# A linear attention with its outputs computed one pair late, and first weights fetched a phase early

## The chip, the cores and the metric

The kernel runs on one core of a Trainium2 chip. The metric is the time of one execution on the device in microseconds (us), as the median of several runs. All work is in float32; large products are made from operands split into a high and a low part of the type fp32r (three products per block of 128 in the contraction: high x high, high x low, low x high).

## The reference

A graph network of two layers on 1250 nodes with 768 features and 40000 edges. Each layer adds up a graph convolution, a global attention and a feed-forward part. In the order of the work:

- layer 0: a layer norm; GAT with 4 heads of 512 (the "heads" phase makes its products and row maxima, the "gat1" phase its sums); linear attention with 12 heads of 64; its projection; a second GAT; a tree-shaped feed-forward part
- layer 1: a layer norm; a GCN; performer attention with 12 heads; its projection and layer norms; causal attention with 12 heads; its projection and routing; a mixture of 8 experts

The linear attention computes for each head, with x the 1250 x 768 input:

```python
q = elu(q) + 1.0;  k = elu(k) + 1.0            # q, k, v = x @ Wq, x @ Wk, x @ Wv, heads of 64
kv = einsum('nd,ne->de', k, v)                 # the state
z = 1.0 / (einsum('nd,d->n', q, k.sum(0)) + 1e-6)
out = einsum('nd,de->ne', q, kv) * z           # then a projection
```

## The kernel before, in words

Each phase is a block with a barrier on both sides: all engines enter it together, and it ends when the last of them is through, SP's waits for its transfers included. At the start of each block GpSimd clears the semaphores of the phase before the last. Tokens lie in NT = 10 tiles of TP = 125 rows; the input of an attention stays in the on-chip memory as split, transposed x (128 x 6 x 1250, high and low).

**The linear attention** (`linear_attention_phase`, L716) works on 6 pairs of heads (PAIRS) in a hardware loop. The weights of a pair (q, k and v, 128 columns each) come in one transfer of 1152 KB (`SplitWeights.load`, L171); ScalarE casts the high part in six blocks (L179), VectorE subtracts to the low part (L184). Per pair TensorE does:

1. q transposed, in three groups of 4, 4 and 2 tiles (500, 500 and 250 columns), 18 products each (L762 to L765, recorded as L149)
2. k and v for each tile, 18 products of 256 columns (L766 to L768); ScalarE takes exp, relu and v (L808 to L810), VectorE finishes k (L833)
3. the state: one product per tile (L773), evicted by VectorE under a mask (L836, L837)
4. the outputs: one product per tile (L780) into two banks in turn; VectorE divides (L841 to L843)
5. ten transposes in three groups into three banks (L786); ScalarE copies them to yT (L813)

Then the loop starts again, with ScalarE's and VectorE's split of the next weights first. GpSimd makes constants (`made`, L747 to L756), for which TensorE, ScalarE and VectorE wait at the start. SP issues in each pair up to four transfers (`moves`, L742) that bring in what the GAT phase needs, and then the next pair's weights.

**The heads' phase** (`gat1_heads_phase`, L921) stores the split h of each pair of tiles to memory, twice 500 KB per two tiles (L996), and ends with SP's wait for the last stores (L1000 to L1004). **The GCN phase** (`gcn_phase`, L2076) loads x during its aggregation (L2110) and stores each tile when it is summed (L2113). **The performer** (`performer_phase`, L2208) and **the causal attention** (`causal_attention_phase`, L2530) use `SplitWeights` too; in both, the first load stands at the start of the phase, and VectorE waits for GpSimd's constants (L2458, L2809) ahead of its first split, TensorE ahead of its first product. Between them lies `projection_norms_phase` (L3278): per tile SP stores x and z (L3308, L3310) and fetches the tile three on (L3300), 375 KB each.

Buffers are taken from one memory (`Memory`, L3126), from the bottom or the top, when a phase or `build` (L3629) asks for them.

## Time and profile before

| what | value |
|---|---|
| median of 3 runs | 4312.0 us (4310.6 to 4313.3) |
| profiled execution | 4310.4 us |
| its span | 4308.7 us |
| TensorE busy | 86% |
| VectorE, ScalarE busy | 50%, 38% |
| granted TensorE clock, mean | 0.925 |
| linear attention | 451.7 to 743.4 us |
| performer, first weight load issued | 1812.3 us |
| causal attention, first weight load issued | 2493.2 us |
| weight load of a pair, issue to landing | 5.1 to 5.3 us (median), up to 8.0 |

The span is the time between the first and the last recorded instruction; the execution has 1.7 us around it. The granted clock is a share of 2.4 GHz: 0.50 is 1.2 GHz. A transpose or a product of float32 that isn't split shows as one or two matrix instructions, each with a weight load of its own (PEld). SPq is SP's queue: its rows are transfers as they are issued.

### The profile page before, as it was taken

The numbers are of one execution on the slowest core, as the hardware profiler recorded it, in microseconds if no ns is written. First come the engines' busy times: TensorE is split into PE (matmuls) and PEld (weight loads), VectorE is DVE, ScalarE is ACT, GpSimd is POOL, SyncE is SP. The second block draws the span as 40 slices with busy tenths as digits, with TensorE's granted clock in tenths as the row PEclk, the third lists the DMA queues.
The fourth block names the chain that finished last, engine by engine and source line by source line (L and its number), as shares of the span: only waits on it lengthen the run. The fifth ranks groups of instructions, "written<-read, shape, count | busy, mean of one in ns | idle before, by whom it ended". The sixth has DMA issues, their size and how long they took to land. (4 is left out here: it accounts for less than half of the span.)

```text
span 4308.7 us, 62591 instructions
## 1 busy us (share of the span) xinstructions
PE 3691.1 (86%) x22862; PEld 3271.3 (76%) x22862; DVE 2168.8 (50%) x4457; ACT 1620.9 (38%) x3209; POOL 310.1 (7%) x226
## 2 busy tenths in 40 slices
PE   5779788789998597898988879998739999999998
PEld 2367677789998486876766856666639999999998
DVE  7799233466664754234443624444534444545443
ACT  8442223266664532033333224344213333333332
POOL 1034000100000000100000000000040000000000
PEclk9989898899999787999998889999859999999999
DMA  3033211222220100200000310000444444444442
GB/s 126 1 132 131 96 46 36 104 65 82 95 78 20 59 37 26 96 12 22 11 0 0 115 51 12 12 12 1 122 111 146 151 153 143 160 154 154 159 150 87
DMA packets 114920, 341.28 MB, mean 79 GB/s; under 512 B 39752, under 2 KB 65121, under 8 KB 99326
## 3 DMA queue, kind: packets, MB, share of 16 engines
q1 hardware_dynamic: 104602, 322.39, 21.4%
q0 software_dynamic: 10080, 15.58, 2.1%
q8 instruction: 167, 2.74, 0.3%
q14 instruction: 71, 0.57, 0.0%
HBM read 271.80 MB, written 69.80 MB: 79 GB/s over the span
## 5 line engine op out<-in xcount | busy, mean ns | idle before, releaser
L149 PE MATMUL psC<-experts_xT_hi,experts_fc_hi 128*128 128x312 f32 x1152 | 358.5, 311 | 25.6 <-DVE experts_xT_lo L3094 14.5
L149 PE MATMUL psC<-experts_xT_lo,experts_fc_hi 128*128 128x312 f32 x1152 | 357.2, 310 | 0.0
L149 PE MATMUL psC<-experts_xT_hi,experts_fc_lo 128*128 128x312 f32 x1152 | 356.6, 310 | 0.0
L3065 DVE TENSOR_TENSOR experts_pr_lo<-experts_raw,experts_pr_hi 128x1536 fp32r<-128x1536 f32 x96 | 168.8, 1758 | 265.5 <-ACT experts_pr_hi L3018 265.5
L3018 ACT CAST experts_pr_hi<-experts_raw 128x1536 fp32r<-128x1536 f32 x96 | 142.0, 1479 | 298.1 <-PE psB L149 298.1
L149 PEld LDWEIGHTS psC<-experts_xT_hi,experts_fc_hi 128*128 128x128 f32 x1152 | 220.6, 192 | 28.7 <-DVE experts_xT_lo L3094 16.1
L3024 ACT ACTIVATE experts_h<-psC 128x312 f32<-128x312 f32 x192 | 82.9, 432 | 406.8 <-PE psC L149 406.7
L149 PEld LDWEIGHTS psC<-experts_xT_hi,experts_fc_lo 128*128 128x128 f32 x1152 | 221.3, 192 | 0.0
L149 PEld LDWEIGHTS psC<-experts_xT_lo,experts_fc_hi 128*128 128x128 f32 x1152 | 220.6, 192 | 0.0
L3065 DVE TENSOR_TENSOR experts_fc_lo<-experts_raw,experts_fc_hi 128x1536 fp32r<-128x1536 f32 x96 | 168.7, 1757 | 49.3 <-ACT experts_fc_hi L3015 45.7
L149 PE MATMUL psA<-gat_e_hi,gat_h_hi 125*128 125x250 f32 x600 | 168.4, 281 | 25.5 <-DVE gat_e_lo L1600 25.5
L149 PE MATMUL psA<-experts_hT_hi,experts_pr_hi 128*128 128x312 f32 x576 | 177.0, 307 | 0.0
L149 PE MATMUL psA<-experts_hT_lo,experts_pr_hi 128*128 128x312 f32 x576 | 176.0, 306 | 0.0
L149 PE MATMUL psA<-experts_hT_hi,experts_pr_lo 128*128 128x312 f32 x576 | 175.9, 305 | 0.0
L149 PE MATMUL psB<-experts_hT_lo,experts_pr_hi 128*128 128x312 f32 x576 | 175.7, 305 | 0.0
L149 PE MATMUL psB<-experts_hT_hi,experts_pr_lo 128*128 128x312 f32 x576 | 175.4, 305 | 0.0
L149 PE MATMUL psB<-experts_hT_hi,experts_pr_hi 128*128 128x312 f32 x576 | 175.3, 304 | 0.0
L149 PE MATMUL psA<-gat_e_lo,gat_h_hi 125*128 125x250 f32 x600 | 168.4, 281 | 0.0
L149 PE MATMUL psA<-gat_e_hi,gat_h_lo 125*128 125x250 f32 x600 | 167.8, 280 | 0.0
L3080 DVE CAST experts_hT_hi<-experts_h 128x624 fp32r<-128x624 f32 x96 | 46.5, 485 | 225.7 <-ACT experts_h L3024 225.7
L3015 ACT CAST experts_fc_hi<-experts_raw 128x1536 fp32r<-128x1536 f32 x96 | 141.5, 1474 | 22.1 <-SPq L2923 18.4
L149 PE MATMUL psC<-xT_hi,causal_w_hi 128*128 128x500 f32 (+1 forms) x324 | 125.5, 387 | 23.8 <-DVE causal_w_lo L184 17.5
(584 smaller groups left out, 10820.0 us busy)
## 6 DMA issues: line engine op xcount, KB each, us to landing
experts_raw<-in_experts SPq DMA_DIRECT2D x96, 1536.0 KB, 6.6
gat_at<-AT_saved SPq DMA_DIRECT2D x20, 610.4 KB
h_hi_saved<-heads_h_hi SPq DMA_DIRECT2D x20, 500.0 KB
h_lo_saved<-heads_h_lo SPq DMA_DIRECT2D x20, 500.0 KB
gat_h_hi<-h_hi_saved SPq DMA_DIRECT2D x16, 625.0 KB
gat_h_lo<-h_lo_saved SPq DMA_DIRECT2D x16, 625.0 KB
x<-in_x SPq DMA_DIRECT2D x20, 375.0 KB
xbuf<-adj_zeros SPq DMA_DIRECT2D x24, 312.0 KB
```

Source lines behind the costliest of these rows:

```text
L149: mm = pe.matmul(out, a[k][x], b[k][y], start=(first and k == 0 and m == 0), stop=(last and k == n - 1 and m == 2))
L3015: act.copy(fc[0][:, (c + n) % 2, :, :], fc_raw(c + n)).then_inc(fc_hi_ready, 1)
L3018: act.copy(pr[0][:, (c + n) % 2, :, :], pr_raw(c + n)).then_inc(pr_hi_ready, 1)
L3024: work.give(act.activation(h[:, c % 2, b, :], work.bank(u)[:, 0:CAP], ACT.Gelu), u)
L3065: dve.tensor_tensor(out, full, high.bitcast(F32), ALU.subtract).then_inc(ready, 1)
L3080: dve.tensor_copy(hT[0][:, s, :, :], h[:, s, :, :]).then_inc(h_hi_ready, 1)
```

## The change

Three things:

- **The linear attention** is unrolled over its pairs. The output product of pair i-1's tile t stands behind the products of pair i's k and v tile t, its transposes behind tiles 5 and 9 and ahead of the last state product; the last pair's stand at the end. The weights are split in two parts with buffers and semaphores of their own: q's (128 columns) at tiles 5 and 6 of the pair before, k's and v's (256 columns) behind its last tile. There are two buffers of transposed q; the q groups share two banks, the three groups of transposes one.
- **The first pair's weights** of the linear, the performer and the causal attention go to a buffer that is taken ahead of the phase before (`first_pair`), and SP loads them there: in the heads at head 2, tile 4; in the GCN behind the loads of x, with a wait ahead of the stores; in the projection at tile 4.
- **The waits for GpSimd's constants** in the linear attention: TensorE's is gone, ScalarE's and VectorE's stand behind the split of the first weights. In the two other attentions they stay where they were.

```diff
 class SplitWeights:
-    def __init__(self, f, source, width):
-        self.source = source
-        self.raw = f.sb("w_raw", [128, KC, width])
+    def __init__(self, f, source, width, raw=None):
+        self.source, self.there = source, raw is not None
+        self.raw = raw if self.there else f.sb("w_raw", [128, KC, width])
...
+    def load_all(self, sp):
+        if self.there:
+            sp.sem_inc(self.loaded, 16)
+        else:
+            self.load(sp, 0)
+        with sp.Fori(1, PAIRS) as i:
+            self.load(sp, i)
...
-def linear_attention_phase(p, yT, moves=()):
+def linear_attention_phase(p, yT, raw, moves=()):
...
-        wide = f.ring("wide", [0, 1, 2], ["act"] * 6)
+        wide = f.ring("wide", [0, 1], ["act"] * 3)
+        turned = f.ring("turned", [2], ["act"] * 3)
...
         def _(sp):
-            w.load(sp, 0)
             for i in range(1, PAIRS):
+                sp.wait_ge(wkv_lo, i * KC)
+                sp.dma_start(raw[:], p.d["qkv0"][i, :, :].rearrange("p (k n) -> p k n", k=KC)).then_inc(w_loaded, 16)
                 for to, source in moves[(i - 1) * 4:i * 4]:
                     sp.dma_start(to, source).then_inc(moved, 16)
-                w.load(sp, i)
...
         def _(pe):
-            pe.wait_ge(made, 6)
-            with pe.Fori(0, PAIRS) as i:
+            def output(i, t):
+                out.acquire(pe, i, t)
+                if t == 0:
+                    pe.wait_ge(q_ready, i * 3 + 3)
+                    acc.await_emptied(pe, i, 0)
+                pe.matmul(out.bank(t)[0:TP, 0:130], qT[:, i % 2, tile_cols(t)], state[:, 0:130],
+                          start=True, stop=True).then_inc(out.filled, 1)
+
+            def turn(i, g):
+                t0, n = GROUPS[g]
+                out.await_emptied(pe, i, t0 + n - 1)
+                turned.acquire(pe, i, g)
+                for j in range(n):
+                    mm = pe.transpose(turned.bank(g)[:, tile_cols(j)], y[:, t0 + j, :], p.ident[0:TP, 0:TP])
+                mm.then_inc(turned.filled, 1)
...
                 for t in range(NT):
                     kv.acquire(pe, i, t)
...
+                    if i:
+                        output(i - 1, t)
+                        if t in (5, 9):
+                            turn(i - 1, t // 9)
                 acc.acquire(pe, i, 0)
                 for t in range(NT):
+                    if i and t == NT - 1:
+                        turn(i - 1, 2)
                     pe.wait_ge(k_ready, i * NT + t + 1)
...
+            for t in range(NT):
+                output(PAIRS - 1, t)
+            for g in range(3):
+                turn(PAIRS - 1, g)
...
         def _(act):
...
                     kv.give(act.copy(v1[:, t, 0:128], kv.bank(t)[0:TP, 128:256]), t)
+                    if i and t in (6, 9):
+                        copy_out(i - 1, t // 3 - 2)
+                    if t == QT and i + 1 < PAIRS:
+                        high(i + 1, wq, slice(0, 128), wq_hi)
+                if i + 1 < PAIRS:
+                    high(i + 1, wkv, slice(128, 384), wkv_hi)
+                if i:
+                    copy_out(i - 1, 2)
...
         def _(dve):
...
                     dve.scalar_tensor_tensor(k[:, t, :], k_exp[:, t % 4, :], 1.0, k_relu[:, t % 4, :],
                                              ALU.min, ALU.add).then_inc(k_ready, 1)
+                    if i:
+                        result(i - 1, t)
+                    if t == QT + 1 and i + 1 < PAIRS:
+                        low(i + 1, wq, slice(0, 128), wq_hi, wq_lo)
...
+                if i + 1 < PAIRS:
+                    low(i + 1, wkv, slice(128, 384), wkv_hi, wkv_lo)
...
 # gat1_heads_phase, SP, ahead of the stores of tile t
+                    if i == 2 and t == 4:
+                        for to, source in moves:
+                            sp.dma_start(to, source).then_inc(moved, 16)
...
 # gcn_phase, SP, between the loads of x and the stores
+            for to, source in moves:
+                sp.dma_start(to, source).then_inc(moved, 16)
+            sp.wait_ge(moved, 16 * len(moves))
...
 # projection_norms_phase, SP, ahead of the stores of tile t
+                if t == 4:
+                    for to, source in moves:
+                        sp.dma_start(to, source).then_inc(moved, 16)
...
 # build
+        def first_pair(to, name):
+            return [(to[:], d[name][0, :, :].rearrange("p (k n) -> p k n", k=KC))]
```

`output`, `turn`, `copy_out`, `high`, `low` and `result` hold the instructions of the old loop (`result` is L840 to L846), with the pair as an argument.

## Rows read from the trace of the kernel before

**Rows 1.** The page, part 1: busy time, share, instructions of each engine.

```profile
PE 3691.1 (86%) x22862; PEld 3271.3 (76%) x22862; DVE 2168.8 (50%) x4457; ACT 1620.9 (38%) x3209; POOL 310.1 (7%) x226
```

**Rows 2.** Waits, 451 to 748 us: total, times, longest.

```profile
PEld psA L149 <- DVE lin_w_lo L184: 35.5, 6, 18.4
```

**Rows 3.** Timeline, first pair boundary: start, duration, instruction [idle before, releaser].

```profile
492.18 2.40 PE L773 MATMUL psB<-lin_v,lin_k 125*128 125x130 f32 x20
...
495.03 0.52 PEld L780 LDWEIGHTS psC<-lin_state,lin_qT 128*125 128x125 f32 x4 [0.64 <-DVE lin_state L837]
...
501.13 2.29 PE L786 MATMUL psA<-ident,lin_y 125*128 125x125 f32 x10
...
503.99 1.28 ACT L179 ACT_TABLE_LOAD   x1
...
506.44 0.78 PE L149 MATMUL psA<-xT_hi,lin_w_hi 128*128 128x500 f32 x1 [3.03 <-DVE lin_w_lo L184]
...
511.15 0.39 PE L149 MATMUL psA<-xT_hi,lin_w_lo 128*128 128x500 f32 x1
```

**Rows 4.** Windows, linear attention: us, busy (instructions) per engine, clock, DMA share, GB/s.

```profile
463.40:495.00 31.60, 31.18 (x243) 30.02 (x241) 5.06 (x15) 8.83 (x36) 0.00 (x0) 1.00 0.18 70
501.00:506.40 5.40, 2.42 (x12) 2.03 (x11) 1.47 (x6) 3.82 (x7) 0.00 (x0) 0.50 0.00 0
506.40:511.40 5.00, 4.96 (x13) 4.02 (x14) 2.33 (x5) 1.46 (x4) 0.00 (x0) 0.53 0.33 90
...
506.40:554.60 48.20, 43.17 (x284) 39.14 (x284) 13.72 (x52) 14.12 (x47) 0.00 (x0) 0.89 0.20 78
```

**Rows 5.** Timeline, projection behind the performer: six transposes' weight loads.

```profile
2471.69 0.63 PEld L3326 LDWEIGHTS psC<-ident,proj_xn 125*128 125x128 f32 x6 [0.55 <-DVE proj_xn L3380]
```

**Rows 6.** Timeline, start of the linear attention.

```profile
451.72 0.35 SPq L174 DMA_DIRECT2D lin_w_raw<-in_qkv  x1
...
455.41 0.09 POOL L755 MEMSET lin_same_head<- 64x1 f32 x1
...
458.19 0.78 PE L149 MATMUL psA<-xT_hi,lin_w_hi 128*128 128x500 f32 x1 [18.10 <-DVE lin_w_lo L184]
```

**Rows 7.** Timeline, ScalarE at the end of the linear attention.

```profile
742.56 0.84 ACT L813 COPY yT<-psA 128x500 f32 x2 [0.26 <-PE psA L786]
```

**Rows 8.** Timeline, VectorE's last instruction of the heads' phase.

```profile
440.18 0.28 DVE L1142 COPY heads_rT<-psB 20x125 f32<-20x125 f32 x1 [0.53 <-PE psB L1035]
```

**Rows 9.** Windows of the heads' phase, and one of the GCN.

```profile
352.00:360.00 8.00, 8.00 (x41) 6.63 (x40) 4.49 (x8) 0.00 (x0) 0.00 (x0) 1.00 0.71 263
385.00:396.00 11.00, 11.00 (x49) 8.79 (x48) 10.89 (x18) 2.15 (x5) 5.60 (x3) 1.00 0.34 121
440.00:448.00 8.00, 0.09 (x1) 0.00 (x0) 0.28 (x1) 0.00 (x0) 0.00 (x0) 0.50 0.34 121
...
1790.00:1792.00 2.00, 2.00 (x13) 2.00 (x12) 1.28 (x2) 0.00 (x0) 0.00 (x0) 1.00 0.00 0
```

**Rows 10.** Timeline, start of the performer.

```profile
1812.30 0.37 SPq L174 DMA_DIRECT2D perf_w_raw<-in_qkv  x1
...
1814.59 0.24 POOL L2266 MEMSET perf_half_norm<- 64x1 f32 x2
...
1821.62 0.76 PE L149 MATMUL psA<-xT_hi,perf_w_hi 128*128 128x500 f32 x1 [17.00 <-DVE perf_w_lo L184]
```

**Rows 11.** Window and timeline, end of the projection, start of the causal attention.

```profile
2475.00:2480.00 5.00, 0.00 (x0) 0.00 (x0) 4.70 (x13) 0.20 (x1) 0.00 (x0) 0.72 0.32 129
...
2479.58 0.25 SPq L3310 DMA_DIRECT2D z_saved<-proj_z  x1
2493.21 0.36 SPq L174 DMA_DIRECT2D causal_w_raw<-in_qkv  x1
...
2496.23 0.29 POOL L2598 TENSOR_SCALAR_AFFINE_SELECT causal_mask<-causal_mask 125x125 f32<-125x125 f32 x1 [0.16 <-POOL causal_mask L2596]
2499.69 0.76 PE L149 MATMUL psC<-xT_hi,causal_w_hi 128*128 128x500 f32 x1 [17.52 <-DVE causal_w_lo L184]
```

More of the change, by code:

```diff
@@ L762, in _ @@
+            for i in range(PAIRS):
                 for g, (t0, n) in enumerate(GROUPS):
                     wide.acquire(pe, i, g)
-                    w.product(pe, i, wide.bank(g)[:, 0:n * TP], w.cols(0, 128), p.xs(t0, n), first_use=(g == 0)
-                              ).then_inc(wide.filled, 1)
+                    x = p.xs(t0, n)
+                    for c in range(KC):
+                        if g == 0:
+                            pe.wait_ge(wq_lo, i * KC + c + 1)
+                        mm = split_product(pe, wide.bank(g)[:, 0:n * TP], [[w[:, c, :] for w in wq]], [x(c)],
+                                           first=(c == 0), last=(c == KC - 1))
+                    mm.then_inc(wide.filled, 1)
@@ L766, in _ @@
                 for t in range(NT):
                     kv.acquire(pe, i, t)
-                    w.product(pe, i, kv.bank(t)[0:TP, 0:256], p.xs(t), w.cols(128, 384)).then_inc(kv.filled, 1)
+                    x = p.xs(t)
+                    for c in range(KC):
+                        if t == 0:
+                            pe.wait_ge(wkv_lo, i * KC + c + 1)
+                        mm = split_product(pe, kv.bank(t)[0:TP, 0:256], [x(c)], [[w[:, c, :] for w in wkv]],
+                                           first=(c == 0), last=(c == KC - 1))
@@ L789, in _, with high, copy_out @@
+            for g in range(3):
+                turn(PAIRS - 1, g)
         @block.scalar
         def _(act):
+            def high(i, parts, cols, ready):
+                act.wait_ge(w_loaded, i * 16)
+                for c in range(KC):
+                    act.copy(parts[0][:, c, :], raw[:, c, cols]).then_inc(ready, 1)
+            def copy_out(i, g):
+                t0, n = GROUPS[g]
+                turned.await_filled(act, i, g)
+                turned.give(act.copy(yT[:, i, tile_cols(t0, n)], turned.bank(g)[:, 0:n * TP]), g)
@@ L818, in _, with low, result @@
             step = Chain(dve, dve_step)
+            def low(i, parts, cols, hi, ready):
+                for c in range(KC):
+                    dve.wait_ge(hi, i * KC + c + 1)
+                    dve.tensor_tensor(parts[1][:, c, :], raw[:, c, cols], parts[0][:, c, :].bitcast(F32),
+                                      ALU.subtract).then_inc(ready, 1)
+            def result(i, t):
+                out.await_filled(dve, i, t)
+                step(dve.tensor_scalar(den[:, t, :], out.bank(t)[0:TP, 128:130], 1e-6, None, ALU.add))
+                step(dve.reciprocal(rden[:, t, :], den[:, t, :]))
+                out.give(dve.tensor_tensor(
+                    y[:, t, :].rearrange("p (h e) -> p h e", h=2),
+                    out.bank(t)[0:TP, 0:128].rearrange("p (h e) -> p h e", h=2),
+                    rden[:, t, :].unsqueeze(2).to_broadcast([TP, 2, DH]), ALU.mult), t)
             acc.open(dve, "dve")
             out.open(dve, "dve")
+            low(0, wq, slice(0, 128), wq_hi, wq_lo)
+            low(0, wkv, slice(128, 384), wkv_hi, wkv_lo)
             dve.wait_ge(made, 6)
-            with dve.Fori(0, PAIRS) as i:
-                step.restart()
-                w.low(dve, i)
+            for i in range(PAIRS):
                 for g, (t0, n) in enumerate(GROUPS):
@@ L999, in _ @@
             send_rows(GH - 1)
+            sp.wait_ge(moved, 16 * len(moves))
             for k in range(2):
@@ L2256, in _ @@
             sp.dma_start(pT[:], p.d["perf_proj"]).then_inc(p_in, 16)
-            with sp.Fori(0, PAIRS) as i:
-                w.load(sp, i)
+            w.load_all(sp)
         @block.gpsimd
@@ L2590, in _ @@
         def _(sp):
-            for i in range(PAIRS):
-                w.load(sp, i)
+            w.load_all(sp)
         @block.gpsimd
```

106 lines of the change are left out of this document (50 added, 56 removed).

## The prediction

> **What bounds the kernel now.** I read the page first: TensorE is busy for 86% of the span and no other engine for more than half [rows 1], so the kernel is a string of phases, each behind a barrier, in most of which TensorE sets the time. What the change can win lies in the places where TensorE stands still. Four phases are touched, and I read the waits of the linear attention, then its clock by windows, then the timeline of one pair boundary, then the timeline at the start of each attention and the transfers in the phase ahead of it.
>
> In the waits of the linear attention (about 451 to 743 us), the weight loads of the q products wait six times, 35.5 us in all, for the low half of the weights [rows 2]. Only one of the six is the start of the phase (18.4 us, most of it the end of the phase before), so each of the five pair boundaries has some 3.4 us there. That is the last link only. The timeline of one boundary shows the rest [rows 3]: the state product of pair 0 ends at 494.58 (492.18 + 2.40), then come the state's eviction, ten outputs in pairs of banks, ten transposes, ScalarE's copies, its table load (1.28 us), the split of the next weights, and the first q product at 506.44. That is 11.9 us in which TensorE does little. The clock falls inside it: granted 1.00 (2.4 GHz) to 495, 0.50 (1.2 GHz) from 501 to 506.4 with the engine less than half busy, and 0.53 for the first 5 us of the next pair [rows 4]. The restart is slow for it: 11 products of 500 columns take 4.71 us (506.44 to 511.15), 0.43 each, where they later start every 0.228 us, so 2.2 us are lost. The boundary repeats: a pair takes 48.2 us from 506.4 to 554.6.
>
> **The change, part by part.**
>
> *Five pair boundaries.* The wait for the outputs, the transposes and the split goes: 11.9 + 2.2 = 14.1 us. The outputs and transposes themselves stay TensorE's work. An output is two passes; four weight loads take 0.52 us in a row, 0.13 each [rows 3], so 20 passes are 2.6 us. (Bounds: 0.11 from the step between loads, 0.147 from the step between their products, 2.2 to 2.9 us.) A transpose at the full clock: six loads in 0.63 us, 0.105 each [rows 5], so ten are 1.05 us; at half clock they took 2.29 for ten, the upper bound. Net 14.1 - 2.6 - 1.05 = 10.4 us per boundary (9.0 to 11.0), five times 52.0 us, pair time 37.8 us.
>
> What might be late next? VectorE has 13.7 us of work in a pair and ScalarE 14.1 [rows 4], against 37.8 us; per tile of k and v (2.4 us with its output) VectorE does one k step of 0.29 and an output's three chained steps, about 1.0 in all. Tile 6 has the six low parts of q on top (0.25 to 0.3 each, about 1.6 us): a sum of 2.6, 0.2 over the tile, taken by the two output banks. The next q weights are split at tiles 5 and 6, ten microseconds early; the k and v part is split under the next q products (36 of 0.228 us and 18 of half that, 10.2 us), ScalarE 2 us and VectorE 2.5 us of it. There is one bank for the transposes; the third group is asked for ahead of the last state product, 2.1 us after the second was made, and ScalarE's copy of 0.58 and the last output are done some 1.0 us before. So I put nothing there. The ring of the q products is down to two banks, but a bank is needed again 8.2 us after it was begun (36 products) and free after 5.5 (18 products and two passes of ScalarE of 0.6). SP now puts the pair's weights ahead of the room's transfers and waits first for the split of the pair before; they land in 5 us and are needed 20 us later: nothing.
>
> *Start of the linear attention.* Now: SP issues the load at 451.72, GpSimd's constants are made at 455.5, the first product starts at 458.19 [rows 6]. After: the data is there, and TensorE and the split no longer wait for the constants. One copy and one subtraction of 128 columns each: about 0.3 each with their semaphores, 0.7 to 1.2 us (the upper end is the way with 384 columns before). The product starts at 452.6, a gain of 5.6 us; if a table load (1.28 us) stands ahead of the first copy, 4.3.
>
> *End of the linear attention.* The last pair's outputs stay as they are, but its three groups of transposes now share one bank: the second waits for ScalarE's copy of the first, the third for the second. Before, the copies ended at 743.40 (742.56 + 0.84) [rows 7]; I count 4 transposes at half clock (1.05 with the way out), a copy (0.58), 2 transposes (0.65), a copy (0.37) and the semaphores after 742.30: 745.2. Cost 1.8 us.
>
> *The load put into the heads' phase.* Here the transfers set the end. VectorE and TensorE are done at 440.5 [rows 8], yet the next phase begins at 451.7, and up to 448 the transfers run at 0.34 of the engines and 121 GB/s, as at 385 to 396 [rows 9]. The queue has no slack from 373 on, where the load is put. A load of 128 rows, 1536 KB in all, in 352 to 360 raised the rate to 263 GB/s, at a share of 0.71: 142 x 8 = 1.14 MB of its 1.57 MB came on top of the stores, 0.43 MB took their place, 3.5 us. For 1152 KB that is 2.7 us: the phase ends 2.7 us later. Bounds: 0, if the end has slack that I don't see, and 9.7 us (1.18 MB at 121 GB/s), if the load takes the stores' whole rate.
>
> The Trainium skill has a rule on this, in "DMA: Bandwidth & Descriptors", section "Why a DMA increments its semaphore by 16 and not by 1": a copy is spread over the largest number of engines up to 16 that divides its slowest dimension, so stores of 125 rows run on 5 engines and a load of 128 rows on 16. The share of 0.34 beside the stores agrees with 5 of 16. By the rule each of the five takes a sixteenth of the load, 72 KB, and the cost worked out from it is an estimate of 3.0 us; the sum by that would be 0.6 us more over both phases.
>
> *Start of the performer.* The load is issued at 1812.3 and the product starts at 1821.62. VectorE's split and TensorE both wait for GpSimd's constants, made at 1814.83 (1814.59 + 0.24) [rows 10]. So what is late next is those: 1814.9 + 0.55 + 0.07 = 1815.5. Gain 6.1 us, not the 8 that the load took. In the phase before, the transfers stand still at 1790 (share 0.00) [rows 9], two tiles ahead of its end, so what the load and the wait for it hold up there is caught up: 0 (at worst 2.7).
>
> *Start of the causal attention.* The same: issue at 2493.21, product at 2499.69, constants ready at 2496.52 (2496.23 + 0.29) [rows 11], which VectorE's split waits for. The product would start at 2497.2: gain 2.4 us (5.2 without the constants). Ahead of it, however, the last store is issued at 2479.58, and the phase ends 13.6 us later; the transfers run at 129 GB/s and a share of 0.32 all the while [rows 11]. The load put in at tile 4 costs there what it costs in the heads: 2.7 us (0 to 9.2). This part as a whole loses 0.3 us.
>
> **Sum.** -52.0 - 5.6 + 1.8 + 2.7 - 6.1 - 2.4 + 2.7 = -58.9 us. The profiled execution took 4310.4 us (span 4308.7 and 1.7 around it); it would take 4251.5. The median of the runs is 1.6 us above it, so the forecast is 4253 us, 1.4% less.
>
> **Rivals.**
> 1. *The restart stays slow.* The clock falls at the boundary all the same, and 2.2 us are lost five times: 4253 + 11 = 4264. For it: the boundary is made of short products and transposes. Against: the state products and the first outputs ran at a granted 1.00, and so did the transposes of rows 5 between products. In the Trainium skill, "TensorE: Matmul & The Clock Gate", Part 4, transposes don't count as a busy engine for the clock; by that rule they would pull it down here. No more than four stand in a row, about 0.4 us. 12%; I count here too an insertion that costs 0.2 us more per tile (50 of them, 10 us).
> 2. *The loads cost their full size* where the stores set the end: +7.0 and +6.5 us, 4267. Against it the rate of 263 GB/s in rows 9. 6%.
> 3. *The loads cost nothing*, the two ends having slack: -5.4, so 4248; with a boundary at 11.0 us, 4245. 9%.
> 4. *The starts don't move*: something else in the phase's opening holds the first product (a table load, the clearing of semaphores). 5.6 + 6.1 + 2.4 = 14.1 back: 4267. That is the case in which the change doesn't do what it says. 3%.
> 5. *Slower:* the clock is granted at 0.50 through the tiles of k and v with outputs among them, as it is in the tail of each pair now. A pair of 37.8 us would take about 34 more, +170 us for five, 4423. It decides from two pairs at half clock on (58.9 / 34 = 1.7). Against it: 463 to 495 at 1.00 with products only, and ten outputs are 2.6 of 37.8 us. 2%.
>
> **Numbers.** Forecast 68%, and its own range is 4247 to 4260. Rivals 12, 6, 9, 3 and 2%. The range for 8 in 10 takes in the forecast, most of rivals 1 and 3 and the bounds of the starts: 4246 to 4266. About 0.2% (8.6 us) is what a measurement tells from no change. Faster: all but rival 5 and an unknown, 97%; same 1%; slower 2%.
>
> **What would show it.** In the changed profile: the first q products of pairs 1 to 5 start every 37.8 us, with a granted clock near 1.00 and no wait of more than 0.3 us at the boundary; if the step is 40 with a slow restart, rival 1. The first SP issue of the linear attention is 2.7 us later against its heads' start than before, and the causal attention's against its projection's. Products start 0.9 us after the linear attention's first possible moment, some 4 us after it in the performer and the causal attention, released by GpSimd's constants. The forecast is wrong if a new wait of TensorE for lin_y or for the copies of the transposes shows up in the tiles, or if either store-bound phase grows by more than 5 us.

## The result and the profile after

The changed kernel took 4245.82 us (median of 4 runs, 4236.78 to 4248.03); the kernel before took 4312.65 beside it (4 runs, 4310.61 to 4314.13). The ratio is 0.9841, with a 95% interval of 0.9824 to 0.9858. Timed again in two later sittings (each with the kernel before run beside it, on a chip of its own) the changed kernel took 4255.0 (5 runs, 4245.36 to 4256.73) and 4252.25 (5 runs, 4246.37 to 4254.60), 0.9854 and 0.986 of the kernel before in the same sittings. All 14 runs have a median of 4249.4. The forecast was 4253 with a range of 4246 to 4266, so the first median lies 7 us below it and just under the range. The profiled execution is the fastest of all 14: 4236.78 us, span 4235.0, against 4310.4 and 4308.7 before, so 73.6 us less, where the medians differ by 66.8.

First the page of the changed kernel (parts 1 and 2), the answer to [rows 1]:

```profile
PE 3654.6 (86%) x22862; PEld 3246.2 (77%) x22862; DVE 2171.4 (51%) x4493; ACT 1616.1 (38%) x3240; POOL 309.6 (7%) x226
...
PEclk9989899899997879999996899999869999999999
```

TensorE is busy for the same share of a shorter span, on the same 22862 instructions. Then the waits of the linear attention (451 to 690 us: total, times, longest), where [rows 2] had 35.5 us in six waits for the low half of the weights:

```profile
PE psA L149 <- DVE lin_wq_lo L876: 14.9, 1, 14.9
```

One wait for the weights is left, that of the phase's start. Three windows, in pairs 1, 2 and 5, answer to [rows 4] (us, then busy time and instructions of PE, PEld, DVE, ACT and POOL, granted clock, DMA share, GB/s):

```profile
491.00:528.00 37.00, 37.00 (x285) 35.57 (x284) 13.38 (x56) 13.02 (x53) 0.00 (x0) 1.00 0.21 75
528.00:565.00 37.00, 37.00 (x286) 35.61 (x285) 13.49 (x57) 13.09 (x52) 0.00 (x0) 1.00 0.26 102
...
639.00:676.00 37.00, 37.00 (x286) 35.60 (x285) 12.26 (x52) 11.89 (x46) 0.00 (x0) 1.00 0.01 2
```

TensorE is busy without a gap and its granted clock stays at 1.00 (2.4 GHz) over five pairs with their fifty outputs and fifty transposes. SyncE's loads of the pairs' weights give the step: they are issued at 459.55, 495.39, 532.50, 569.57 and 606.64, so 37.1 us apart once the first pair is through. Before, the five steps were 48.3, 48.2, 48.0, 47.6 and 48.0. The timeline of the first boundary answers to [rows 3]:

```profile
490.56 2.40 PE L815 MATMUL psB<-lin_v,lin_k 125*128 125x130 f32 x20
492.71 0.47 PE L149 MATMUL psA<-xT_hi,lin_wq_hi 128*128 128x500 f32 x1
493.02 0.39 PE L149 MATMUL psA<-xT_lo,lin_wq_hi 128*128 128x500 f32 x1
493.25 0.39 PE L149 MATMUL psA<-xT_hi,lin_wq_lo 128*128 128x500 f32 x1
```

The q products start as the last state product ends (0.25 us ahead of the end of its row, 490.56 + 2.40), and their next ones follow 0.23 us apart; the restart at 0.43 is gone. New waits of TensorE for `lin_y` and for the copies of the transposes do show in this phase, but only behind the last pair's products, from 678.9 us on.

The next table cuts the two profiled executions at the same landmarks. "To the memset" means GpSimd's first memset of the next phase, which marks the phase's opening.

| stage | before | after | difference | forecast |
|---|---|---|---|---|
| heads' phase to the linear attention's memset | 207.02 | 210.45 | +3.4 | +2.7 |
| from there to its first product | 4.50 | -1.05 | -5.5 | -5.6 |
| first product to the projection's first issue | 285.65 | 233.67 | -52.0 | -50.2 |
| memset to the performer's first product | 8.33 | 2.27 | -6.1 | -6.1 |
| projection to the causal attention's memset | 106.03 | 111.16 | +5.1 | +2.7 |
| from there to its first product | 4.56 | 2.12 | -2.4 | -2.4 |
| tree, layer norm and GCN, to the performer's memset | 220.63 | 219.13 | -1.5 | 0 |
| routing | 179.13 | 171.37 | -7.8 | 0 |
| projection and both GAT layers | 694.81 | 692.57 | -2.2 | 0 |
| all the rest | | | -4.7 | 0 |

The six places that the forecast priced come to -57.5 us, against -58.9 forecast. The other 16.2 us stand in stages whose instructions nobody touched, except for the load in the GCN. So the question for the experiments was twofold: is the second part an effect of the change or scatter, and is each of the six sizes what it seems in one pair of traces?

### The profile page after: what moved, and what is told of

It reads as the page before. It is cut to its first block and busy times, and to the rows that moved or that the text cites. A ratio compares the mean times of both kernels' runs of the same rounds, so it can differ in the third digit from the quotient of the medians.

```text
span 4235.0 us, 62145 instructions
## 1 busy us (share of the span) xinstructions
PE 3654.6 (86%) x22862; PEld 3246.2 (77%) x22862; DVE 2171.4 (51%) x4493; ACT 1616.1 (38%) x3240; POOL 309.6 (7%) x226
## 5 line engine op out<-in xcount | busy, mean ns | idle before, releaser
L3139 DVE TENSOR_TENSOR experts_fc_lo<-experts_raw,experts_fc_hi 128x1536 fp32r<-128x1536 f32 x96 | 168.7, 1758 | 50.2 <-ACT experts_fc_hi L3089 41.7
L421 DVE TENSOR_SCALAR adj_of_key<-adj_iota,adj_key 125x500 bf16<-125x500 int16 x416 | 119.4, 347 | 51.8 <-DVEq L412 30.4
```

The lines of the kernel that those rows point to most:

```text
L421: dve.tensor_scalar(of_key[:, b, k, :], iota[:, c * BK:(c + 1) * BK], key[:, bass.ds(group * EG + k, 1)], None, ALU.is_equal).then_inc(one ...
L3139: dve.tensor_tensor(out, full, high.bitcast(F32), ALU.subtract).then_inc(ready, 1)
```

## The experiments

### Each half alone, and both kernels again

`e1_lin_alone`: the new order in the linear attention, with all three first loads inside their phases.

```diff
-            for i in range(1, PAIRS):
-                sp.wait_ge(wkv_lo, i * KC)
+            for i in range(PAIRS):
+                if i:
+                    sp.wait_ge(wkv_lo, i * KC)
```

> The new order inside the linear attention with its split weights and single bank for transposes; the first weights of all three attentions are loaded inside their own phases, as before. Theory A (the changed places give what the two traces show of them, the rest of the gain is where TensorE's granted clock falls in phases that nobody touched, and that moves with every kernel): the stretch from the first product of the linear attention to the first issue of the projection behind it is 233 to 236 us (285.65 before, 233.67 in the changed kernel), so -50 to -52 us there, heads' phase, GCN's start, norms and causal start as before within 0.5; the total is -52 us give or take 8 for the untouched phases. Theory B (the new order also makes later phases faster, by another placement in memory or by code): -52 there and another -7 to -15 in the phases from the GCN to the first expert, total -60 to -67.

4259.39 us (4248.75 to 4264.72, 5 runs) against 4311.75 before (23 runs), ratio 0.9868 [0.9849, 0.9888], so -52.4. The stretch from the first product to the projection is 233.88 us, as in the changed kernel, and the total is theory A's. Three places that were to be as before within 0.5 us were not: the heads' phase took 216.62 and not 207.02, the performer's start 6.19 and not 8.33, the projection 106.72 and not 106.03. Of the later stages, the routing (170.55) and the causal attention (537.4, before 541.5) came out shorter here, and projection and GAT layers longer (697.9, before 694.8).

`e2_loads_alone`: the loads ahead with the old loop.

```diff
-            w.load(sp, 0)
+            sp.sem_inc(w.loaded, 16)
```

> The three first loads are made ahead, the linear attention keeps its old loop (it waits for GpSimd's constants before its first product). From the places in the two traces: heads' phase +3.5, start of the linear attention -2 to -3 (its first product then waits for the constants, made 3.8 us after the start, instead of for the load), start of the performer -5.8, norms +4.9, start of the causal attention -2.2: sum -1.6 to -2.6 us. Theory A: -2 us give or take 8, the rest being clock in untouched phases. Theory B (the loads ahead change the later phases, for instance by what they leave on the queues): the routing behind the causal attention is 171 us as in the changed kernel and not 179 as before, total -10 to -15.

4307.78 us (12 runs), ratio 0.9989 [0.9977, 1.0001]: -4, hardly told from nothing. The heads' phase took 216.0, 9.0 more than in the first trace of the kernel before, where 3.5 was expected. The start of the linear attention missed its expectation too. It took 4.45 us from the memset to the first product, as before (4.50), and not 2 to 3 less. Its timeline shows why:

```profile
464.69 0.09 POOL L762 MEMSET lin_same_head<- 64x1 f32 x1
464.96 1.28 ACT L186 ACT_TABLE_LOAD   x1 [27.19 <-POOL lin_same_head L762]
466.25 2.58 ACT L186 CAST lin_w_hi<-lin_w_raw 128x384 fp32r<-128x384 f32 x6
466.79 2.90 DVE L191 TENSOR_TENSOR lin_w_lo<-lin_w_raw,lin_w_hi 128x384 fp32r<-128x384 f32 x6 [19.21 <-ACT lin_w_hi L186]
467.41 0.79 PE L149 MATMUL psA<-xT_hi,lin_w_hi 128*128 128x500 f32 x1 [20.19 <-DVE lin_w_lo L191]
```

ScalarE waits for GpSimd's constants and then loads its table, and all that took as long as the load of the weights had. In `e1_lin_alone`, where the wait for the constants is gone but the load is not, it was 3.85. So either alone gives 0.05 or 0.65 us, and both together 5.5: two waits of equal length stood side by side there. In [rows 6] the constants come at 455.5 and the product 2.7 us later, which is the table load, the copy and the subtraction; in the changed kernel no table load stands there. The routing behind it took 174.28, which is neither theory's number, and by the next runs says nothing.

`e3_after_again` and `e4_before_again` are the two kernels, unaltered.

> The changed kernel once more, unaltered, for the spread of its untouched phases. Theory A: the changed places repeat within 0.5 us (heads' phase 208.5, linear attention 233.7 from the first product, performer's start 4.3, norms 109.0, causal start 4.3), while the routing (171.4 us) and the others may come out at another length, up to 8 us more, as the granted clock falls at other places; the time lies between 4237 and 4248. Theory B: all phases repeat within 0.5 us, the routing at 171.4.

> The kernel before once more, unaltered, for the same purpose. Theory A: its phases outside the changed places come out at lengths that differ by several us from the first trace (routing 171 to 180 us, first expert 162 to 165, proj0 to GCN's end 1063 to 1068), the time within 3 us of 4312. Theory B: they repeat within 0.5 us (179.1, 164.7, 1067.7).

4255.0 us (5 runs, ratio 0.9854 [0.9836, 0.9872]) and 4312.7 us (12 runs, ratio 0.9996 [0.9985, 1.0007]). Theory B, that all repeats within 0.5 us, is out. Theory A holds in kind, with more scatter than it said: the changed kernel's 4255.0 lies above its 4237 to 4248, and the changed places repeat within 1.1 us and not 0.5 (in `e3_after_again` 210.02, -1.05, 232.59, 2.27, 111.40, 2.12). The 1.1 us of the linear attention lie at its end: from the last pair's first state product to the projection it is 14.5 us in the first trace, at a mean granted clock of 0.77, and 13.3 in this one, at 0.93. Also in this one, projection and GAT layers took 700.13 and not 692.57, and the routing 175.05. In `e4_before_again` the heads' phase took 213.18 and not 207.02, and the routing 174.26. The third execution of the changed kernel settles the routing.

> The changed kernel a third time, as the reference of this sitting. By the sum of the changed places over all traces so far (linear attention -52.8, its start -5.5, heads' load +2, GCN -1.5, performer's start -4.9, projection +4.3, causal start -2.4: -61 us on 4311) its median is 4246 to 4255; nothing in its changed places differs by more than 1 us from the two traces of it. A median under 4243 or over 4258 would say that a term is missing.

`e9_after_third` took 4252.25 us (5 runs), ratio 0.986 [0.9838, 0.9882], in the middle of what its sum said; its changed places are within 1.5 us of the other two. In its routing the same instructions took 179.2 us, as long as in the kernel before. Three windows of the routing in the first execution of the changed kernel, from 30 us behind its first issue (columns as above):

```profile
3008.00:3038.00 30.00, 30.00 (x187) 29.83 (x186) 20.94 (x48) 7.63 (x15) 3.71 (x4) 1.00 0.49 92
3038.00:3068.00 30.00, 26.51 (x173) 26.10 (x172) 19.72 (x47) 7.64 (x16) 3.35 (x4) 1.00 0.82 246
3068.00:3098.00 30.00, 26.61 (x170) 26.12 (x170) 17.59 (x76) 5.72 (x11) 7.96 (x8) 0.87 0.36 65
```

and the same in the third:

```profile
3013.00:3043.00 30.00, 30.00 (x188) 29.79 (x187) 20.95 (x48) 7.63 (x15) 3.71 (x4) 1.00 0.51 92
3043.00:3073.00 30.00, 25.76 (x169) 25.38 (x167) 19.39 (x46) 7.45 (x16) 3.35 (x4) 1.00 0.81 249
3073.00:3103.00 30.00, 28.59 (x156) 28.43 (x157) 16.58 (x70) 3.79 (x9) 4.23 (x4) 0.74 0.24 38
```

In the third stretch one execution has a granted clock of 0.87 and the other of 0.74, with 170 products done against 156. Over all 14 traces of the study the routing took 169.3 to 179.2 us, whichever kernel it stood in, projection and GAT layers 692.6 to 700.1, the performer 563.7 to 570.9, the causal attention 536.9 to 543.3. What the change seemed to win there is scatter, and the profiled execution had drawn the short side of most of it. The three executions of the changed kernel come from three sittings, so their traces alone don't tell scatter between executions from a difference between chips; that the runs of one kernel in one sitting spread over 31 us (4296.61 to 4327.53, the kernel before) shows that there is scatter on one chip too. What sets it stays open.

### Which part of the boundary gives what

`e5_outputs_moved` keeps the outputs among the next pair's products, and splits all of the next weights at the pair's end.

```diff
-                    if t == QT and i + 1 < PAIRS:
-                        high(i + 1, wq, slice(0, 128), wq_hi)
                 if i + 1 < PAIRS:
+                    high(i + 1, wq, slice(0, 128), wq_hi)
```

> The changed kernel, with the whole of the next pair's weights split at the pair's end (ScalarE after the last tile of k and v, VectorE after the state) instead of the part for q at tiles 5 and 6. What is read is the stretch from the first product of the linear attention to the first issue of the projection behind it: 285.6 before, 233 in the changed kernel. Theory A (nearly all of the gain is that outputs and transposes leave the boundary; early splitting only saves the last link): a boundary stops TensorE for VectorE's two state instructions and the first low part, 1.0 to 1.5 us each, the stretch is 238 to 241 us and the clock stays at 1.00. Theory B (the wait at the boundary also brings the clock down, as before): 2.2 us more per boundary, 249 to 252 us.

4257.76 us (4 runs), ratio 0.9867 [0.9844, 0.9891]. The stretch took 238.97 us, 5.6 more than the changed kernel (mean of five traces: 233.3), 1.1 per boundary. Theory A holds. The wait in its timeline is the one expected, behind VectorE's state instructions (0.74 us from the last state product to the q product at each boundary), and the products go on at full speed:

```profile
501.42 0.29 DVE L905 TENSOR_TENSOR lin_state<-psB,lin_same_head 128x128 f32<-128x128 f32 x1 [1.31 <-PE psB L815]
501.63 0.15 DVE L906 TENSOR_TENSOR lin_state<-psB,lin_same_head 128x2 f32<-128x2 f32 x1
501.70 1.29 DVE L875 TENSOR_TENSOR lin_wq_lo<-lin_w_raw,lin_wq_hi 128x128 fp32r<-128x128 f32 x6
502.12 0.47 PE L149 MATMUL psA<-xT_hi,lin_wq_hi 128*128 128x500 f32 x1 [0.74 <-DVE lin_wq_lo L875]
```

`e6_split_early` does the other half: outputs and transposes at their pair's end, on three banks, and the q weights split at tiles 5 and 6.

```diff
-                    if i:
-                        output(i - 1, t)
-                        if t in (5, 9):
-                            turn(i - 1, t // 9)
...
+                for t in range(NT):
+                    output(i, t)
+                for g in range(3):
+                    turn(i, g)
```

> The changed kernel, with each pair's outputs and transposes back at the pair's own end on three banks, as before, and the next pair's q weights still split at tiles 5 and 6. Same stretch. Theory A: the q product follows the last transpose (503.4 in rows 3) and not the split (506.44): 3.0 us less per boundary, and the slow restart stays, since TensorE does little from 495 to 503 either way: 285.6 - 15 = 270 us (268 to 272). Theory B (the wait for the weights was the cost, as the list of waits reads with 35.5 us for six): 285.6 - 17 to - 26, so 259 to 268 us.

4279.52 us (4 runs), ratio 0.9929 [0.9905, 0.9954]. The stretch took 267.21, 18.4 less than the 285.65 before, 3.7 per boundary: just past theory A's end (268), and inside the upper end of theory B's range. Theory A had the split's 3.0 us right: from the last state product's end to the q product the five boundaries take 9.3, 9.1, 9.0, 9.0 and 9.0 us, where they took 11.9 to 12.0. Of the slow restart it is right in part. The first boundary restarts quickly:

```profile
505.87 2.29 PE L783 MATMUL psA<-ident,lin_y 125*128 125x125 f32 x10
507.82 0.77 PE L149 MATMUL psA<-xT_hi,lin_wq_hi 128*128 128x500 f32 x1
508.38 0.51 PE L149 MATMUL psA<-xT_lo,lin_wq_hi 128*128 128x500 f32 x1
508.73 0.39 PE L149 MATMUL psA<-xT_hi,lin_wq_lo 128*128 128x500 f32 x1
```

The ten transposes are still at half clock, but from the third product on the step is 0.23. At each later boundary the restart is slower. Windows of 5 us behind the first and the fifth boundary show it in the granted clock (before, the window in [rows 4] had 0.53, and the fifth boundary 0.66):

```profile
507.80:512.80 5.00, 5.00 (x22) 4.21 (x21) 1.01 (x4) 1.05 (x3) 0.00 (x0) 0.92 0.58 208
683.40:688.40 5.00, 5.00 (x19) 4.09 (x18) 1.03 (x4) 0.85 (x2) 0.00 (x0) 0.73 0.00 0
```

Eleven steps from the first q product take 2.97, 3.32, 3.54, 3.70 and 3.82 us at the five boundaries; in the kernel before they took 4.70, 4.53, 4.15, 4.51 and 4.15, and at the full clock (the changed kernel) they take 2.6. So the slow restart costs 1.8 us a boundary before, 0.9 here and nothing in the changed kernel. Why it grows from boundary to boundary here is not shown.

Outputs moved alone gave 46.7 us (285.65 - 238.97), the early split alone 18.4, and both 52.3. They overlap by 12.8 us: each takes away part of the same stop of 12 us (outputs moved leaves 0.7 of it, the early split 9.0) and part or all of the same slow restart.

### What a load costs where the stores set the end

`e7_loads_thrice` makes the load three times in the heads' phase and three times in the projection.

```diff
-                if t == 4:
+                if t in (1, 4, 7):
+                    sp.wait_ge(moved, 16 * (t // 3))
```

> The changed kernel, with the load ahead made three times instead of once into the same tile, in the heads' phase (heads 1, 2 and 3, tile 4) and in the projection (tiles 1, 4 and 7); the two more are useless work. Theory A (each load takes its share of the store-bound transfers, 2.7 us by the forecast, 3.7 by the mean of the traces): projection to the first memset of the causal attention 111.1 + 5.4 to 7.4 = 116.5 to 118.5 us, heads' phase the same on top of its scatter of 207 to 217, total +11 to +15 us on the changed kernel. Theory B (the ends have slack, the longer phases of the changed kernel are scatter): 111 us and no more than +2 in all.

4267.01 us (4 runs), ratio 0.9893 [0.9872, 0.9915], +17.6 on the changed kernel's 14-run median: theory A, and 2.6 us past its end of +15; the places below add up to some 11. The projection stage took 118.97 us, 6.9 more than the mean of 112.1 that six traces with one load have (110.9 to 114.3), 3.4 per load, from one trace. The heads' phase took 220.86, more than in any other trace, but its whole length varies by 9 us among traces with one load, so a cost per load has to be read from a part of it.

The part that counts is from the last store of a high part ahead of the load, the twelfth, to the phase's end. In the kernel before and in the changed one:

```profile
367.80 1.33 SPq L996 DMA_DIRECT2D h_hi_saved<-heads_h_hi  x1
453.69 0.21 POOL L749 MEMSET lin_same_head<- 128x132 f32 x1 [19.34 <-issue]
```

```profile
368.76 1.35 SPq L1068 DMA_DIRECT2D h_hi_saved<-heads_h_hi  x1
374.13 3.54 SPq L1064 DMA_DIRECT2D lin_w_raw<-in_qkv  x1
457.61 0.21 POOL L760 MEMSET lin_same_head<- 128x132 f32 x1 [21.78 <-issue]
```

That is 85.9 us without the load and 88.9 with it. Over all traces it is 85.8 to 88.6 in the five without a load behind that store (mean 86.8), 88.4 to 89.7 in the eight with one (mean 89.0) and 91.3 in `e7_loads_thrice`, with two: 2.2 us per load. Most of the phase's scatter lies ahead of that store, which is issued 121.1 to 129.3 us into the phase (`e7_loads_thrice` left out).

`e10_no_causal_load` puts the causal attention's load back inside its phase.

```diff
-        projection_norms_phase(p, yT, p.x_saved, out, z_saved, moves=first_pair(pair_raw, "qkv2"))
+        projection_norms_phase(p, yT, p.x_saved, out, z_saved, moves=())
```

> The changed kernel with the causal attention's first load back inside its own phase. Theory A (the load costs 3 to 4.3 us where stores run and gives 2.4 back): projection to the first memset of the causal attention 106 to 109.5 us in place of 111 to 114, its first product 4.5 us after the memset in place of 2.1, in all -1 to -2 us on the changed kernel. Theory B (the load ahead pays): +1 us or more.

4250.42 us (5 runs) beside 4252.25 for the changed kernel in the same sitting, -1.8, as theory A has it, though the runs alone could not tell that from nothing. The stages can: 108.13 to the memset and 4.31 to the first product, against 111.29 and 2.12 in `e9_after_third`, so 1.0 less in sum. Over all traces the projection stage took 108.0 us without the load (seven traces, 105.8 to 110.1) and 112.1 with it (six, 110.9 to 114.3). The load ahead costs 4.1 us there and gives 2.4 back at the causal attention's start. The cost stands between two of SP's stores, the fifth and the sixth of x. Before and after:

```profile
2441.62 0.37 SPq L3308 DMA_DIRECT2D out<-proj_x  x1
2451.18 0.34 SPq L3308 DMA_DIRECT2D out<-proj_x  x1
```

```profile
2377.70 0.39 SPq L3384 DMA_DIRECT2D causal_w_raw<-in_qkv  x1
2378.13 0.32 SPq L3387 DMA_DIRECT2D out<-proj_x  x1
2391.57 0.34 SPq L3387 DMA_DIRECT2D out<-proj_x  x1
```

These are 9.6 and 13.4 us; over the same thirteen traces 9.3 to 10.0 without the load (mean 9.7) and 12.8 to 14.7 with it (mean 13.7).

### A better version

`e8_best` issues the linear attention's load at the start of the heads' phase, issues the causal attention's load in the performer, moves the waits for the constants behind the first products, and gives the last pair's transposes three banks.

```diff
-                    if i == 2 and t == 4:
+                    if i == 0 and t == 0:
...
 # performer, SP
             w.load_all(sp)
+            sp.wait_ge(w.lo_ready, PAIRS * KC)
+            for to, source in moves:
+                sp.dma_start(to, source).then_inc(moved, 16)
...
 # performer, PE; VectorE and the causal attention in the same way
-            pe.wait_ge(made, 4)
-            pe.wait_ge(p_in, 16)
             for u, blocks in pieces:
                 piece(0, u, blocks)
+            pe.wait_ge(made, 4)
+            pe.wait_ge(p_in, 16)
...
-            for g in range(3):
-                turn(PAIRS - 1, g)
+            turn(PAIRS - 1, 0)
+            for g in range(1, 3):
+                turn(PAIRS - 1, g, wide, g - 1)
```

> The changed kernel, with the linear attention's load at the very start of the heads' phase, the causal attention's load issued in the performer (into the performer's own raw tile, after its last split), the waits for GpSimd's constants in the performer and the causal attention behind the first products, and the last pair's transposes on three banks. Theory A (loads cost where stores run, starts wait for constants): projection 111.1 to 107.4 us (-3.7), performer's first product 1.5 to 2 us earlier, the causal attention's 2 to 2.6 us earlier, tail of the linear attention -1 to -1.5, heads' phase -2.7 under its scatter: -11 to -13 us on the changed kernel, a median of 4236 to 4242. Theory B (the starts have another limit behind the constants, the loads cost nothing): -2 to -4, 4244 to 4250.

> The kernel with the load at the start of the heads' phase, the causal load in the performer, the constants' waits moved and the tail on three banks, once more beside the changed kernel: 11 to 14 us under it, as the places of its first trace add up (tail -2.3, performer's start -2.4, causal start -2.9, projection -3 to -4.3, heads 0 to -2.7).

> The same kernel with the linear attention's load back at head 2, tile 4, of the heads' phase. Theory A (it takes 2.7 to 3.2 us of the stores' transfers there): heads' phase 2.7 to 3.2 us longer than the kernel with the early load, in the time +2 to +3 us under a scatter of 4. Theory B (a load of all engines costs the same wherever it stands, as the stores' queue runs from 260 us on): within 1 us.

| kernel | time, us | ratio to before | heads' phase | tail and pairs | projection | performer, causal start |
|---|---|---|---|---|---|---|
| changed (`e9_after_third`) | 4252.25 | 0.986 [0.9838, 0.9882] | 210.36 | 234.08 | 111.29 | 2.27, 2.12 |
| `e8_best` | 4234.66 | 0.9828 [0.9808, 0.9848] | 209.97 | 230.78 | 109.84 | -0.11, -0.81 |
| `e11_best_again` | 4231.14 | 0.9816 [0.9794, 0.9838] | 210.13 | 231.69 | 110.09 | -0.12, -0.80 |
| `e12_best_late_load` | 4236.52 | 0.9826 [0.9802, 0.9849] | 210.22 | 232.08 | 105.79 | -0.11, -0.80 |

`e8_best` and `e11_best_again` are the same kernel. Both came out lower than expected: `e8_best` at 4234.66 where 4236 to 4242 was said (its two starts gave 2.4 and 2.9 us, more than expected, its projection 1.3 in place of 3.7), and `e11_best_again` 21 us under the changed kernel beside it where 11 to 14 was said. It is faster than both kernels: the slowest of the five runs of `e11_best_again` (4233.85) is 12.5 us under the fastest of the five of the changed kernel beside it (4246.37). The medians differ by 21 us there, where the places add up to 11 by the means of all traces: the linear attention's end 1.8, the performer's start 2.4, the causal start 2.9, the projection 4.1. The other 10 us are no effect that I can name. The performer took 563.67 us in that trace and 568.79 in the changed kernel's, the routing 175.26 and 179.23, and both vary so in other traces. The timeline shows the performer's start, with the product ahead of GpSimd's memset:

```profile
1752.52 2.90 DVE L191 TENSOR_TENSOR perf_w_lo<-perf_w_raw,perf_w_hi 128x384 fp32r<-128x384 f32 x6 [6.77 <-ACT perf_w_hi L186]
1753.23 0.76 PE L149 MATMUL psA<-xT_hi,perf_w_hi 128*128 128x500 f32 x1 [8.20 <-DVE perf_w_lo L191]
1753.34 1.20 POOL L2348 MEMSET perf_v<- 125x1320 f32 x1 [42.86 <-remote]
```

Where the load stands in the heads' phase made no difference: 209.97 and 210.13 early, 210.22 late. The runs of that kernel (4223.96 to 4242.61) can't tell it from the other two. Theory B of `e12_best_late_load` holds as far as the stage's length shows, and the stores say the same: with the early load the twelfth store is issued at 124.1 us into the phase, with the late one at 121.8, and the 2.3 us are paid behind it instead (85.8 and 86.0 against 88.4). So the load costs the same at either place.

## Why the number missed, and which terms held

*The step that failed* is the term for the stages that nobody touched, which the sum put at nothing and the range gave no room. They came out 16.2 us shorter in the profiled execution. The experiments show 14.7 of them to be scatter and leave the GCN's 1.5 open (the paragraph on the untouched phases below). The other terms were each off by less, and in both directions.

*The boundaries* were priced at -10.4 us each; the first full pair step went from 48.2 to 37.1, -11.1, and the mean of steps 2 to 5 from 47.9 to 37.1, -10.9. The term that was mis-sized most is the output. I took 0.13 us a pass, and the bound of 0.11 from the step between loads was right. The timeline of one tile shows it, two output passes among products 0.118 apart:

```profile
509.65 0.28 PE L149 MATMUL psB<-lin_wkv_lo,xT_hi 128*125 128x256 f32 x1
509.77 0.28 PE L149 MATMUL psB<-lin_wkv_hi,xT_lo 128*125 128x256 f32 x1
509.89 0.39 PE L776 MATMUL psC<-lin_state,lin_qT 128*125 128x130 f32 x2
510.03 0.36 PE L149 MATMUL psB<-lin_wkv_hi,xT_hi 128*125 128x256 f32 x1
510.23 0.28 PE L149 MATMUL psB<-lin_wkv_lo,xT_hi 128*125 128x256 f32 x1
```

From 507.70 to 510.03 a tile of k and v with its output takes 2.33 us, and 18 products of 0.118 are 2.12, so an output costs 0.21 to 0.22, ten of them 2.2 and not 2.6. Two other terms were off and nearly cancel: the q product now starts 0.25 us ahead of the end of the state product's row, so 12.1 us of stop went and not 11.9, and the slow restart, priced at 2.2 from the first boundary, cost 1.8 in the mean of five. The ten transposes took the 1.05 priced. (The bounds of the boundary are 8.9 and 10.85 by the forecast's own terms, not 9.0 and 11.0.) The part as a whole: -52.0 in the first pair of traces, -52.6 by the means of three traces before (285.9) and five after (233.3), where -50.2 was forecast with the tail.

*The tail*: the state products of the last pair start 12.4 us ahead of the projection's first issue before (731.47 to 743.84) and 14.5 after (675.74 to 690.23), +2.1 for the +1.8 forecast. Five traces with the changed kernel's tail and loads have 13.3 to 14.8, mean 14.1, so +1.7. On three banks it is 11.6 in `e8_best` (675.35 to 686.91), 12.9 and 12.6 in the two others. The waits are those forecast, for ScalarE's copies:

```profile
686.19 0.58 ACT L833 COPY yT<-psA 128x500 f32<-128x500 f32 x1 [7.65 <-PE psA L784]
686.91 1.07 PE L784 MATMUL psA<-ident,lin_y 125*128 125x125 f32 x4 [0.76 <-ACT yT L833]
688.74 0.65 PE L784 MATMUL psA<-ident,lin_y 125*128 125x125 f32 x2 [0.76 <-ACT yT L833]
```

*The starts* came out as priced: -5.5, -6.1 and -2.4. Performer and causal attention are released by GpSimd's constants, as the forecast said and `e8_best` confirmed by moving that wait (in the performer together with the one for `perf_pT`). Only the performer's start is also a matter of which trace one reads: the load took 8.33 us there in the first trace of before and 6.87 and 6.19 in two others, so the mean gain is 4.9.

*The loads beside the stores* were priced at +2.7 each. In the projection it is +4.1 by thirteen traces and 3.4 by the tripled load. That term was mis-sized: its cost was read off a window of another phase, with the rate of 263 GB/s in [rows 9]. In the heads' phase the +3.4 of the first pair of traces is no measurement: without the load three traces took 207.0 to 216.6 us, with one load ten took 210.0 to 219.0, and both means are 212.3. Counted from the twelfth store it is +2.2, near the 2.7 forecast. The estimate of 3.0 us, worked out from the number of engines in the Trainium skill, "DMA: Bandwidth & Descriptors", section "Why a DMA increments its semaphore by 16 and not by 1", lies between the 2.2 of the heads' phase and the 4.1 of the projection; no run here tells it from my 2.7.

*The untouched phases* were put at nothing: they came out 14.7 us shorter in the profiled execution, and 1.5 more in the GCN. The repeats of both kernels show the 14.7 to be scatter. For the GCN the 1.5 us look like an effect at first: the stage took 220.6 in three traces without the load and 218.9 to 219.2 in nine of eleven with it. The windows of its first products, in the kernel before and then in the changed one, show where they are:

```profile
1684.00:1690.00 6.00, 6.00 (x27) 6.00 (x27) 3.69 (x8) 3.26 (x7) 0.00 (x0) 0.72 0.00 0
```

```profile
1627.50:1633.50 6.00, 6.00 (x35) 6.00 (x36) 3.63 (x8) 3.26 (x7) 0.00 (x0) 1.00 0.00 1
```

The same products ran at a granted 0.72 and at 1.00. But `e10_no_causal_load`, which has the load, took 220.43, and `e8_best` 219.94, so the load alone doesn't decide it. What does stays open, and whether these 1.5 us belong to the change. With the means of all traces the changed places come to -52.6 - 5.5 + 2.2 - 4.9 + 4.1 - 2.4 = -59.1 us, and the three comparisons of the medians gave -66.8, -56.8 and -57.5, their mean -60.4. The forecast's -58.9 is close to both, in part by luck: the linear attention's stretch gave 2.4 us more than forecast and the performer's start 1.2 less, the projection's load cost 1.4 more and the other 0.5 less. That the first median fell out of the range is the luck of the draw as well: the two later medians of the same kernel, and the median of all 14 runs, lie inside it. The three runs of the kernel before that I had lay within 2.7 us of each other, and I took that for the scatter of a median; 23 runs later they spread over 31 us (4296.61 to 4327.53). A low end 7 us under the forecast, less than the 8.6 us that the forecast itself names as the least difference a measurement tells, had no room for it.

*The rivals.* Rival 1 (slow restart) and rival 5 (half clock in the tiles) are out by the windows at 1.00, and the dearer insertion counted in rival 1 by the 0.21 to 0.22 us that one took. The rule of rival 1, from the Trainium skill, "TensorE: Matmul & The Clock Gate", Part 4, that transposes don't count as a busy engine, would pull the clock down here; groups of four and two among products left it at a granted 1.00. Rival 2 (full size) is out: 3.4 to 4.1 us and not 6.5 in the projection, 2.2 and not 7.0 in the heads' phase. Rival 3 (the loads cost nothing) gave 4245 to 4248 and so the first median, by a wrong reason: both costs are there. Rival 4 (the starts don't move) fell for the changed kernel, and is what happens when the loads alone are moved: `e2_loads_alone` left the linear attention's start at 4.45 us.

## What to carry to other kernels

Move what an engine waits for among its next work, and take away both of two waits that end together, or neither pays: here the load and the constants gave 0.05 and 0.65 us alone and 5.5 together, while outputs moved and weights split early overlapped by 12.8 of 65. A load put beside stores that set a phase's end is paid there, so put it where the transfers stand idle, into a tile whose last use is over (the performer's own weights here). Cut two traces at the same landmarks and repeat the unaltered kernel before crediting a change with anything outside the places that it touches.

## What was not expected of the hardware

The same instructions at the same place get different granted clocks from one execution to the next: the routing took 171.4, 175.1 and 179.2 us in three executions of one kernel (in three sittings), and the windows show the difference in the granted clock. The store-bound heads' phase varies by more, 207 to 219 us with no more than one load in it, and most of that lies in its first 121 to 129 us. And how slow the restart behind a stop is differs among like boundaries of one execution: in `e6_split_early` eleven steps took 2.97 us behind the first boundary and 3.82 behind the fifth, behind stops of 9.3 and 9.0 us, and in the kernel before 4.15 to 4.70 behind stops of 11.9 to 12.0.
